# The Sturm sweeps of an eigenvector kernel as two interleaved chains of 64 steps

**Profiler page.** One profiled execution on the slowest core, in us unless ns is written; L12 is line 12 of the kernel. 1 busy time (PEld: TensorE's weight loads), 2 busy tenths in 40 slices (PEclk: granted clock), 3 DMA queues, 4 the chain that ended last, 5 costly groups with the idle time before them and its releaser, 6 DMA issues.

```text
span 1768.2 us, 25450 instructions
## 1 busy us (share of the span) xinstructions
PE 1292.7 (73%) x5951; PEld 1067.5 (60%) x5951; DVE 1324.6 (75%) x6292; ACT 611.8 (35%) x2145; POOL 391.3 (22%) x2101
## 2 busy tenths in 40 slices
PE   7999999999866677752434323342978999999998
PEld 5777888888745555541222211241757668989897
DVE  7898988888888888888979988897572235555555
ACT  2222222222334442221112111230213367777776
POOL 4333333433455555540000000000000001000000
PEclk9999999999999999997656665575999999999999
DMA  6000000000000000000000000000000000000001
GB/s 156 1 1 1 1 1 1 1 2 1 1 1 1 1 1 1 1 1 0 0 1 0 1 0 1 1 1 1 0 1 1 0 1 1 1 1 25 1 25 48
DMA packets 23403, 12.65 MB, mean 7 GB/s; under 512 B 5075, under 2 KB 22230, under 8 KB 23254
## 3 DMA queue, kind: packets, MB, share of 16 engines
q1 hardware_dynamic: 23254, 11.03, 2.4%
HBM read 6.83 MB, written 4.19 MB: 6 GB/s over the span
## 4 chain that ended last, share of the span: by engine, by line
DVE 49%; PE 31%; issue 9%; POOL 5%; ACT 4%; DVEq 1%; POOLq 0%
PE bank L783 9%; DVE O L982 7%; DVE pa L981 7%; PE bank L785 6%; DVE A L911 4%; PE bank L560 3%; PE bank L563 3%; DVE O L893 2%; DVE junk L863 2%; DVE zc L905 2%; DVE wk L897 2%; PE bank L701 2%; PE bank L728 2%; ACT H L507 2%; DVE NG L878 2%
## 5 line engine op out<-in xcount | busy, mean ns | idle before, releaser
L507 ACT ACTIVATE H<-bank,gate_b 128x128 f32<-128x128 f32 (+2 forms) x624 | 213.5, 438 | 81.9 <-PE bank L785 79.3
L563 PEld LDWEIGHTS bank<-O 128*128 128x128 f32 x764 | 201.5, 344 | 0.0
L783 PE MATMUL bank<-O,WlT 128*128 128x128 f32 (+1 forms) x896 | 191.8, 328 | 7.7 <-DVE O L1244 5.6
L641 PE MATMUL bank<-chg,fold 128*128 128x512 bf16 x64 | 31.4, 544 | 221.9 <-DVE chg L956 221.9
L572 PE MATMUL bank<-O,y 128*128 128x2 f32 x510 | 142.4, 349 | 65.4 <-DVE y L863 59.9
L560 PE MATMUL bank<-ident,O 128*128 128x128 f32 x382 | 148.3, 457 | 46.9 <-DVE O L893 35.6
L394 ACT ACTIVATE ncp<-pc,RC 128x2 f32<-128x2 f32 (+1 forms) x254 | 74.9, 295 | 293.4 <-DVE RC L884 293.4
L572 PEld LDWEIGHTS bank<-O,y 128*128 128x128 f32 x510 | 128.2, 312 | 77.6 <-issue 72.2
L785 PE MATMUL bank<-H,WlT 128*128 128x128 f32 (+2 forms) x768 | 169.1, 301 | 0.0
L783 PEld LDWEIGHTS bank<-O,WlT 128*128 128x128 f32 x896 | 148.0, 192 | 24.6 <-issue 7.3
L563 PE MATMUL bank<-O 128*128 128x1 f32 x764 | 162.8, 305 | 0.0
(11 more groups left out here) (364 smaller groups left out, 2958.5 us busy)
## 6 DMA issues: line engine op xcount, KB each, us to landing
X<-in_x SPq DMA_DIRECT2D x2, 2048.0 KB, 13.4
out<-X SPq DMA_DIRECT2D x32, 128.0 KB, 1.9
adj_sb<-in_adj SPq DMA_DIRECT2D x1, 256.0 KB, 3.0
W1s<-in_L_gnn_W SPq DMA_DIRECT2D x1, 64.0 KB, 10.9
W2s<-in_L_gnn_W SPq DMA_DIRECT2D x1, 64.0 KB, 3.9
Wg0s<-in_L_gnn_Wg SPq DMA_DIRECT2D x1, 64.0 KB, 3.6
Wg1s<-in_L_gnn_Wg SPq DMA_DIRECT2D x1, 64.0 KB, 3.7
Wl<-in_L_gnn_Wih SPq DMA_DIRECT2D x1, 0.5 KB, 6.8
```

The costliest lines, as they stand in the source:

```text
L507: ins = a(gates[:, q, i, 0:n], gate_at(p, q, i), fn, bias=gate_b[:, p - 1, i:i + 1])
L563: ins = mm(bank[0][:, 0:1], R[:, b, k, 0:1].to_broadcast([P, P]), R[:, b, k, 0:1], start=(b == bl[0]), stop=(b == 1))
L783: last = mm(gate_at(p, q, i), WlT[:, 0, p - 1, i, :], window(c, p, t, part), start=True, stop=(t == 0))
```

**Old kernel.**

| | us |
|---|---|
| median of 3 runs | 1768.78 (1768.65 to 1770.25) |
| profiled execution, its own time | 1770.09 |
| span of its profile | 1768.2 |
| VectorE busy, share of the span | 1324.6, 75% |
| TensorE matmul busy, share of the span | 1292.7, 73% |
| ScalarE busy | 611.8 |
| chain that ended last: VectorE, TensorE | 49%, 31% |
| of it the two lines of the recurrence, L982 and L981 | 7%, 7% |

**Computes.**

```python
L_norm = d_inv_sqrt[:, None] * L * d_inv_sqrt[None, :]
_, U = jnp.linalg.eigh(L_norm)
agg = jnp.einsum('mn,bnd->bmd', U.T, features)
h = jax.nn.relu(agg @ W1 + b1)
out = h @ W2 + b2
x = x + jnp.einsum('nm,bmd->bnd', U, out)
...
x = x + gnn_and_lstm(relu(layernorm(x)))
```

**Change tried.** The 128 steps of a partition are split into two blocks of 64, both run at the same time. The first block is a recurrence of w columns as before. The second starts in the middle, where the values are not known, so it carries two basis solutions u and v: 2w columns. The instructions of the two blocks alternate. At the end the first block's last two values combine u and v into the true end values, and a correction (corr) repairs the count of sign changes. There is one rescaling in the middle, one at the end, with its parts spread over several steps, and the copies are gone. Signs and their products are taken over both blocks at once, half as many and twice as wide, and the end values go to TensorE ahead of the last products.

```diff
-    NCH = STEPS // CH
+    BLK = STEPS // 2
+    NCH = BLK // CH
...
+        def ring_a(j):
+            return (j - 1) % 16
+
+        def ring_u(j):
+            return 16 + (j - 1) % 16
+
+        def ring_v(j):
+            return 32 + (j + 1) % 4
 
...
-                        a(sgn[:, o + 1:o + 9, 0:w], poly[:, o + 2:o + 10, 0:w], ACT.Sign).then_inc(S["sgn_ready"], 1)
...
+                    a(sgn[:, :, o + 1:o + 9, 0:w], rings[:, :, o:o + 8, 0:w], ACT.Sign).then_inc(S["sgn_ready"], 1)
...
+                    if n + 1 == n1:
+                        pe.wait_ge(S["ends_in"], s + 1)
+                        for o in range(2):
+                            last = mm(bank[6 + o][:, 0:2 * w], sel[:, o].rearrange("p a r -> p (a r)"), ends[:, :, 0:w], start=True, stop=True)
+                        last.then_inc(S["ends_ps"], 1)
+                        pe.wait_ge(S["corr_ready"], s + 1)
+                        mm(bank[0][:, 0:w], fold[:].rearrange("p a r -> p (a r)"), corr[:, 0:w], start=False, stop=False)
...
-                tt(chg[:, o:o + 8, 0:w], sgn[:, o + 1:o + 9, 0:w], sgn[:, o:o + 8, 0:w], ALU.mult).then_inc(S["chg_ready"], 1)
+                tt(chg[:, :, o:o + 8, 0:w], sgn[:, :, o + 1:o + 9, 0:w], sgn[:, :, o:o + 8, 0:w], ALU.mult).then_inc(S["chg_ready"], 1)
+
+            def pair(j, w):
+                return poly[:, ring_u(j):ring_v(j) + 1:ring_v(j) - ring_u(j), 0:w]
+
+            def begin(w):
+                for row, rows, val in ((14, 1, 0.0), (15, 1, 1.0), (30, 1, 0.0), (31, 2, 1.0), (33, 1, 0.0)):
+                    ins = v.memset(poly[:, row:row + rows, 0:w], val)
+                return mark(ins)
 
...
-                    dve.wait_ge(S["sgn_ready"], 2 * s * NCH)
-                v.memset(poly[:, 0], 0.0)
-                link(v.memset(poly[:, 1], 1.0))
-                for c in range(NCH):
-                    u = s * NCH + c
-                    for i in range(CH):
-                        k = CH * c + i
-                        if u and i % 8 == 0:
-                            dve.wait_ge(S["sgn_ready"], 2 * u - 1 + i // 8)
-                        if u and i == 8:
-                            dve.wait_ge(S["sgn_carry"], u)
-                        if i % 8 == 4 and (c or i > 8):
-                            changes(2 * u + i // 8 - 1, w)
-                        link(stt(out=pa[:, 0:w], in0=lam[:, 0:w], scalar=dbh[:, k:k + 1], in1=poly[:, i + 1, 0:w], op0=ALU.subtract, op1=ALU.mult))
-                        ins = stt(out=poly[:, i + 2, 0:w], in0=poly[:, i, 0:w], scalar=neh[:, k:k + 1], in1=pa[:, 0:w], op0=ALU.mult, op1=ALU.add)
-                        if i % 8 < 7:
-                            link(ins)
+                if s == 0:
+                    dve.wait_ge(S["v_ready"], K)
+                    dve.wait_ge(S["wy_act"], 1)
+                    begin(w)
+                lam2 = lam[:, 0:w].unsqueeze(1).to_broadcast([P, 2, w])
+                dve.wait_ge(S["dve_link"], n_link[0])
+                done_a = done_b = ("dve_link", n_link[0])
+                for j in range(BLK):
+                    n = 2 * s * NCH + j // 8
+                    if n >= 2 and j % 8 == 0:
+                        dve.wait_ge(S["sgn_ready"], n - 1)
+                    if j % 8 == 4 and j > 8:
+                        changes(n - 1, w)
+                    if j == 36:
+                        dve.wait_ge(S[done_a[0]], done_a[1])
+                        mark(tt(poly[:, 2:4, 0:w], poly[:, 2:4, 0:w], pr[:, 0:1, 0:w].to_broadcast([P, 2, w]), ALU.mult))
+                        done_a = ("dve_link", n_link[0])
+                        uv_now = poly[:, 18:46].rearrange("p (e i) w -> p e i w", e=2)[:, :, 0:2, 0:w]
+                        dve.wait_ge(S[done_b[0]], done_b[1])
+                        mark(tt(uv_now, uv_now, pr[:, 1:2, 0:w].unsqueeze(1).to_broadcast([P, 2, 2, w]), ALU.mult))
+                        done_b = ("dve_link", n_link[0])
+
+                    dve.wait_ge(S[done_a[0]], done_a[1])
+                    mark(stt(out=pa[:, 0:w], in0=lam[:, 0:w], scalar=dbh[:, j:j + 1], in1=poly[:, ring_a(j), 0:w], op0=ALU.subtract, op1=ALU.mult))
+                    prod_a = n_link[0]
+
+                    dve.wait_ge(S[done_b[0]], done_b[1])
+                    mark(stt(out=pb2[:, :, 0:w], in0=lam2, scalar=dbh[:, BLK + j:BLK + j + 1], in1=pair(j, w), op0=ALU.subtract, op1=ALU.mult))
+                    prod_b = n_link[0]
+
+                    dve.wait_ge(S["dve_link"], prod_a)
+                    mark(stt(out=poly[:, ring_a(j + 1), 0:w], in0=poly[:, ring_a(j - 1), 0:w], scalar=neh[:, j:j + 1], in1=pa[:, 0:w], op0=ALU.mult, op1=ALU.add))
+                    done_a = ("dve_link", n_link[0])
+
+                    dve.wait_ge(S["dve_link"], prod_b)
+                    ins = stt(out=pair(j + 1, w), in0=pair(j - 1, w), scalar=neh[:, BLK + j:BLK + j + 1], in1=pb2[:, :, 0:w], op0=ALU.mult, op1=ALU.add)
+                    if j % 8 == 7:
+                        ins.then_inc(S["poly_half"], 1)
+                        done_b = ("poly_half", n + 1)
+                    else:
+                        mark(ins)
+                        done_b = ("dve_link", n_link[0])
+                    if j in (31, 59):
+                        dve.wait_ge(S[done_b[0]], done_b[1])
+                        ra = ring_a(j)
+                        uv_now = poly[:, 30:34] if j == 31 else poly[:, 26:38].rearrange("p (e i) w -> p e i w", e=2)[:, :, 0:2]
+                        v.tensor_reduce(pm[:, 0, 0:w], poly[:, ra:ra + 2, 0:w].rearrange("p i w -> p w i"), AX.X, ALU.max, apply_absolute_value=True)
+                        if j == 31:
+                            mark(v.tensor_reduce(pm[:, 1, 0:w], uv_now[:, :, 0:w].rearrange("p i w -> p w i"), AX.X, ALU.max, apply_absolute_value=True))
                         else:
-                            ins.then_inc(S["poly_half"], 1)
-                            dve.wait_ge(S["poly_half"], 2 * u + i // 8 + 1)
-                    if c % 2 == 0:
-                        link(v.tensor_copy(poly[:, 0:2, 0:w], poly[:, CH:CH + 2, 0:w]))
-                        continue
-
-                    x0, x1 = poly[:, CH, 0:w], poly[:, CH + 1, 0:w]
-                    stt(out=pm[:, 0:w], in0=x0, scalar=-1.0, in1=x0, op0=ALU.mult, op1=ALU.max)
-                    link(stt(out=pr[:, 0:w], in0=x1, scalar=-1.0, in1=x1, op0=ALU.mult, op1=ALU.max))
-                    link(stt(out=pm[:, 0:w], in0=pm[:, 0:w], scalar=TINY, in1=pr[:, 0:w], op0=ALU.max, op1=ALU.max))
-                    link(v.reciprocal(pr[:, 0:w], pm[:, 0:w]))
-                    tt(poly[:, 0, 0:w], x0, pr[:, 0:w], ALU.mult)
-                    ins = tt(poly[:, 1, 0:w], x1, pr[:, 0:w], ALU.mult)
-                    if c + 1 < NCH:
-                        link(ins)
-                ins.then_inc(S["ends_in"], 1)
+                            mark(v.tensor_reduce(pm[:, 1, 0:w], uv_now[:, :, :, 0:w].rearrange("p e i w -> p w e i"), AX.XY, ALU.max, apply_absolute_value=True))
+                        scale = n_link[0]
+                    elif j in (32, 60):
+                        dve.wait_ge(S["dve_link"], scale)
+                        mark(ts(pm[:, :, 0:w], pm[:, :, 0:w], TINY, None, ALU.max))
+                        scale = n_link[0]
+                    elif j in (33, 61):
+                        dve.wait_ge(S["dve_link"], scale)
+                        mark(v.reciprocal(pr[:, :, 0:w], pm[:, :, 0:w]))
+                        scale = n_link[0]
+                x_ab, x_uv = ab[:, :, 0:w], uvs[:, :, 0:w]
+                dve.wait_ge(S[done_b[0]], done_b[1])
+                tt(x_ab, poly[:, 14:16, 0:w], pr[:, 0:1, 0:w].to_broadcast([P, 2, w]), ALU.mult)
+                link(tt(x_uv, poly[:, 30:34, 0:w], pr[:, 1:2, 0:w].to_broadcast([P, 4, w]), ALU.mult))
+                tt(x_uv[:, 0:2], x_uv[:, 0:2], x_ab[:, 1:2].to_broadcast([P, 2, w]), ALU.mult)
+                link(tt(x_uv[:, 2:4], x_uv[:, 2:4], x_ab[:, 0:1].to_broadcast([P, 2, w]), ALU.mult))
+                tt(ends[:, :, 0:w], x_uv[:, 0:2], x_uv[:, 2:4], ALU.add).then_inc(S["ends_in"], 1)
+                tt(pb2[:, 0, 0:w], x_ab[:, 0], x_ab[:, 1], ALU.mult)
+                link(tt(pb2[:, 1, 0:w], x_ab[:, 0], poly[:, 31, 0:w], ALU.mult))
+                dve.wait_ge(S["ends_in"], s + 1)
+                link(tt(pb2[:, 1, 0:w], pb2[:, 1, 0:w], ends[:, 1, 0:w], ALU.mult))
+                ts(pb2[:, 0, 0:w], pb2[:, 0, 0:w], 0.0, 2.0, ALU.is_gt, ALU.mult)
+                link(ts(pb2[:, 1, 0:w], pb2[:, 1, 0:w], 0.0, 2.0, ALU.is_gt, ALU.mult))
+                tt(corr[:, 0:w], pb2[:, 1, 0:w], pb2[:, 0, 0:w], ALU.subtract).then_inc(S["corr_ready"], 1)
                 changes(2 * (s + 1) * NCH - 1, w)
+                if s + 1 < SWEEPS:
+                    begin(WIDTH[s + 1])
```

(112 more changed lines are left out.)

**Predicted.** VectorE alone was taken to set the time in the sweeps. Steps 59 us less and the wait about 6 us less, with sign products and rescaling about level, gave a gain of 66 us: 1702 us, range 1690 to 1724.

**Effect.** New time over old: 0.9594, so faster.

The changed kernel takes 1697.23 us (median of 4 runs, 1696.75 to 1698.65), the kernel before 1769.45 us in the same session. The ratio is 0.9594, 95% interval 0.9582 to 0.9606: 72 us faster.

A forecast was written before the change was run, and what follows sets the result against it.

The forecast's parts named there:

- The overlap per instruction: VectorE in the sweeps: an independent instruction holds the engine about 0.085 us less than it lasts, a dependent one 0.035 us more.
- The price of 256 columns: Recurrence at w = 128: an instruction of 256 columns estimated at 470 ns, from 59 ns growth between 64 and 128 columns.
- The steps: Recurrence steps of the three sweeps on VectorE: from 261 us to 202 us, 59 us less.
- The order inside a step: Recurrence: one instruction of the other chain between dependents lets them overlap; a step at w = 64 costs 0.92 us.
- The wait for the end values: VectorE's wait in the sweeps, 8.6 us in all, shrinks by about 6 us as the transfer runs behind other work.
- Sign products and rescaling: In the sweeps: about the same column work in fewer instructions, level with the new combination, 3 us less at best.
- Nothing later changes: Part behind the sweeps: unchanged, so the whole gain of 66 us moves the end.
- The strongest way to a slower kernel: Recurrence: alternating chains don't overlap, steps cost 294 us, 33 us more, kernel about 1795 us; chance of slower 0.03.

**Why the prediction was right.**

The main cause, shown by a run: VectorE starts an instruction before the one ahead has ended (0.20 us after the start of one that lasts 0.28 us), but one that waits for the one ahead only after that end (0.32 us after the start). With every instruction of the recurrence made to wait for the one before it, and nothing else altered, the changed kernel took 1790.3 us in place of 1697.2: the overlap is worth 93 us, and without it the change would have been 21 us slower than the kernel before, since two basis solutions in the second block mean more columns: the steps have 768 instructions before and after, but half of them are now twice as wide, and with the waits they took 294 us against 263 before. The net of the two is the measured 72 us.

- **The overlap per instruction.** The prediction read from pairs of other instructions in the trace that an independent one holds the engine about 0.085 us less than it lasts and a dependent one 0.035 us more. It applied this to the recurrence's two instructions, for which the trace of before had no independent pair; that was an assumption. The nearest pair, two instructions of the same operation without scalars from columns at the start of a rescaling, stood 0.14 us apart at 0.22 us each, which agrees. It held: 0.20 and 0.26 us between starts for durations of 0.28 and 0.35 us, and 0.32 and 0.39 us where the wait was put back.
- **The price of 256 columns.** The prediction estimated 470 ns for an instruction of 256 columns from the step from 64 to 128 columns; 473 and 489 ns were measured as means, and 0.40 us from start to start where it had 0.39.
- **The steps.** The prediction had the recurrence of the three sweeps fall from 261 to 202 us. Without a few instructions that last about 1 us longer than others of their shape (last section) it took 263.1 us before and 202.2 after. This term is 60.9 us of the gain; forecast 59. The 2 us are on the side of before: the prediction took 0.38 us for an instruction of 128 columns, where the starts lie 0.39 us apart.
- **The order inside a step.** One instruction of the other block stands between two dependents, which the prediction held to be enough. It was: a step of 64 columns took 0.91 us, forecast 0.92. With the two instructions of a block put side by side the kernel took 1746.6 us, 49 us more.
- **The wait for the end values.** VectorE's wait for them was forecast to shrink by 6 of 8.6 us; it vanished. With their transfer on TensorE alone put back behind the last sums the kernel took 1704.6 us, 7.4 us more, and VectorE waited 6.6 us; the other 2 us of the wait went with the rest of the change.
- **Sign products and rescaling.** The prediction took them as level, 3 us less at best. The sign products lost 11.8 us; 8.6 of it is the wait and 1.1 one instruction that lasted too long, so about 2 us are theirs. Rescalings, copies and the new combination together fell by 8.9 us, from 33.9 to 25.0. But about 8 us of the 33.9 and 1 us of the 25.0 were instructions that lasted too long, most of which now fall on the recurrence, so about 2 us are the rescaling's own. Together that is about 4 us. In the kernel before, leaving out two of the four rescalings of a sweep saved 10.6 us; the change spends about as much on combining the two blocks.
- **Nothing later changes.** The part behind the sweeps took 616.0 us before and 615.4 after, so the whole gain moved the end.

The forecast gain of 66 us is 59 for the steps, 6 for the wait and, though the prediction doesn't name it, about 1 for the sign products and rescaling. The sum came to 1702 us against 1697.2: the missing 5 us are the wait (2.6 us more than forecast), the steps (2 us more) and the sign products and rescaling (about 3 us more), less small losses, above all 1.5 us by which the sweeps began later in the span.

The strongest way to a slower kernel, no overlap at all, was forecast at about 1795 us. The run that made it so took 1790.3 us.

The Trainium skill, page "VectorE: DVE Perf Modes", section "The DRAIN you can't avoid", says that the next VectorE instruction doesn't start until the pipeline is empty and that a semaphore after each costs nothing, measured there on copies; the page's section "Rules for kernel authors" concludes that chained operations call for fewer operations, not fewer semaphores. For these instructions the runs differ: with the same operations, waits that held each to the one before cost 93 us. The first section adds that an instruction that isn't held starts earlier, and with that sentence the trace agrees (0.20 us from the start of an instruction that lasts 0.28 us to the next).

The Trainium skill, page "Perfetto Trace Analysis", section "Per-instruction lifecycle: what the profiler-reported window actually captures", says that the end that the profiler reports is the acknowledged write and that the next instruction may begin to fetch before it. The trace agrees: durations of neighbours overlap by about 0.08 us unless one waits for the other.

**What to carry to other kernels.**

A recurrence of short VectorE instructions is priced by the distance between starts, not by durations: in the trace, find one pair of dependent and one of independent instructions of about the same width, and take the difference (here 0.12 us on 0.32 us, for instructions of 64 columns). If a second chain can be made, even with 50% more columns, alternate its instructions with those of the first, so that no instruction stands right behind the one that it waits for; with a block's two instructions side by side half of the overlap was lost (49 of 93 us). When the work lies on one engine, look also at the order in which another engine hands back the small result that ends the stage: here that was 7 us for moving two matrix products.

**What the runs showed of the hardware that was not expected.**

Now and then a VectorE instruction lasts about 1 us longer than others of its shape, with no wait named. The VectorE timeline of the kernel after (start us, duration us):

```profile
823.28 0.34 DVE L1028 SCALAR_TENSOR_TENSOR O<-O,neh,RC 128x128 f32<-128x128 f32 x1
823.54 1.28 DVE L1016 SCALAR_TENSOR_TENSOR pa<-lam,dbh,O 128x64 f32<-128x64 f32 x1
824.75 1.36 DVE L1020 SCALAR_TENSOR_TENSOR RC<-lam,dbh,O 128x128 f32<-128x128 f32 x1
```

And of the kernel before, in a rescaling:

```profile
845.41 0.22 DVE L997 TENSOR_TENSOR O<-O,pr 128x64 f32<-128x64 f32 x1
845.56 1.32 DVE L998 TENSOR_TENSOR O<-O,pr 128x64 f32<-128x64 f32 x1
...
939.90 0.95 DVE L996 RECIPROCAL pr<-pm 128x128 f32<-128x128 f32 x1
940.88 1.41 DVE L997 TENSOR_TENSOR O<-O,pr 128x128 f32<-128x128 f32 x1
```

In the sweeps these come to about 13 us in 13 instructions before and 11 to 12 us in 12 after. They often lie some 70 to 80 VectorE instructions apart, but also from about 30 to about 190, with now and then two in a row, and they hit whatever line stands there: with two of the four rescalings of a sweep left out of the kernel before, some moved into the recurrence, whose time rose by 4.1 us. No run here tests what causes them.
